# A routed two-pass expert network around attention: routing from the transposed input alone, statistics taken behind the gathers

**Profiler page.** How to read it: one execution, slowest core, us unless ns; L and a number is a source line. 1 busy time by engine, 2 the same in 40 slices (tenths; PEclk the granted TensorE clock), 3 DMA queues, 4 the chain that set the end, 5 groups by cost and what they waited for, 6 DMA issues and landing times.

```text
span 660.1 us, 14782 instructions
## 1 busy us (share of the span) xinstructions
PE 606.1 (92%) x4554; PEld 583.1 (88%) x4555; DVE 433.3 (66%) x1100; ACT 418.6 (63%) x943; POOL 275.5 (42%) x279
## 2 busy tenths in 40 slices
PE   7847899999999999978999998689999999999993
PEld 6835899999999999967998897489999999999993
DVE  1565585866767768637788868458575786676841
ACT  1653666767766877636777775287468668576740
POOL 1226324454454761333243422343446465445122
PEclk9997799999999999989999998699999999999997
DMA  9983333325335433137112022332343352433000
GB/s 288 373 324 106 142 98 109 118 101 183 101 103 165 123 114 123 57 90 246 43 56 100 33 100 100 134 118 98 103 162 90 125 174 59 155 113 98 25 19 19
DMA packets 35131, 80.65 MB, mean 122 GB/s; under 512 B 8964, under 2 KB 23436, under 8 KB 29952
## 3 DMA queue, kind: packets, MB, share of 16 engines
q1 hardware_dynamic: 26368, 63.13, 28.9%
q0 software_dynamic: 8704, 16.79, 8.0%
HBM read 61.16 MB, written 23.74 MB: 129 GB/s over the span
## 4 chain that ended last, share of the span: by engine, by line
PE 77%; DVE 8%; ACT 5%; DMA 4%; issue 3%; POOL 1%; DVEq 0%; ACTq 0%; POOLq 0%; SPq 0%
PE bank L1241 23%; PE bank L1242 23%; PE bank L1243 23%; PE bank L1246 4%; ACT shapes L528 2%; DMA xe<-xg,row_idx 1%; DMA xg<-xe 1%; ACT xe L545 1%; PE bank L1256 1%; PE bank L1317 1%; DVE at_lo L844 1%; DMA xg<-xe,row_idx 1%; PE bank L1473 1%; DVE w1l L882 1%; POOL xe L444 0%
## 5 line engine op out<-in xcount | busy, mean ns | idle before, releaser
L545 ACT ACTIVATE xe<-bank,b1s 128x256 f32<-128x256 f32 (+1 forms) x256 | 126.8, 495 | 98.9 <-PE bank L1243 98.3
L917 DVE TENSOR_TENSOR lo_part<-xe,hi_part 128x256 fp32r<-128x256 f32 (+1 forms) x256 | 111.6, 453 | 99.8 <-ACT hi_part L551 99.8
L1241 PE MATMUL bank<-w2h,hi_part 128*128 128x256 f32 (+1 forms) x584 | 165.9, 284 | 0.9 <-DVEq L949 0.9
L1242 PE MATMUL bank<-w2l,hi_part 128*128 128x256 f32 (+1 forms) x584 | 165.1, 283 | 0.0
L1243 PE MATMUL bank<-w2h,lo_part 128*128 128x256 f32 (+1 forms) x584 | 164.6, 282 | 0.0
L1241 PE MATMUL bank<-zth,w1h 128*128 128x256 f32 (+1 forms) x512 | 154.7, 302 | 6.1 <-DVE ztl L908 6.1
L1243 PE MATMUL bank<-zth,w1l 128*128 128x256 f32 (+1 forms) x512 | 153.6, 300 | 0.0
L1242 PE MATMUL bank<-ztl,w1h 128*128 128x256 f32 (+1 forms) x512 | 153.1, 299 | 0.0
L450 POOL DMA_INDIRECT xe<-xg,row_idx x96 | 118.9, 1239 | 41.5 <-issue 28.4
L551 ACT CAST hi_part<-xe 128x256 fp32r<-128x256 f32 (+1 forms) x256 | 110.4, 431 | 12.8 <-ACT xe L545 2.3
L1241 PEld LDWEIGHTS bank<-w2h,hi_part 128*128 128x128 f32 (+1 forms) x584 | 108.8, 186 | 1.9 <-issue 1.1
(11 more groups left out here) (170 smaller groups left out, 1019.3 us busy)
## 6 DMA issues: line engine op xcount, KB each, us to landing
raw<-w SPq DMA_DIRECT2D x31, 1024.0 KB, 5.2
xg<-xe SPq DMA_DIRECT2D x7, 1072.0 KB, 5.1
arena<-x_t SPq DMA_DIRECT2D x16, 256.0 KB, 4.2
xe<-x SPq DMA_DIRECT2D x8, 512.0 KB, 6.0
out<-xe SPq DMA_DIRECT2D x8, 512.0 KB, 2.9
xe<-xg SPq DMA_DIRECT2D x7, 512.0 KB, 6.8
xe<-b SPq DMA_DIRECT2D x16, 128.0 KB, 3.1
xe<-xg,row_idx POOLq DMA_INDIRECT x96, 3.8
```

The costliest lines, as they stand in the source:

```text
L545: s_.activation(h, bank[2 + i % 4][:, 0:c1 - c0], ACT.Gelu, bias=b1s[:, x.b, f:f + 1]).then_inc(e_g, 1)
L917: v_.tensor_tensor(hl[:, f, c0:c1], hbuf[:, i % NH, 0:c1 - c0], hh[:, f, c0:c1].bitcast(F32), ALU.subtract).then_inc(e_hl, 1)
L1241: t_.matmul(o, ah, bh, start=first, stop=False)
L1242: t_.matmul(o, ah, bl, start=False, stop=False)
```

**Timings so far.**

| what | value |
|---|---|
| measured time | 661.41 us (660.03 to 663.04) |
| the profiled execution: own time, span | 661.85 us, 660.1 us |
| PE busy | 606.1 us (92%) |
| VectorE busy | 433.3 us (66%) |
| ScalarE busy | 418.6 us (63%) |
| GpSimd busy | 275.5 us (42%) |
| chain that ended last | PE 77%, DVE 8%, ACT 5%, DMA 4%, issue 3% |
| moved by DMA | 80.65 MB |

**Computes.**

```python
# x: (8, 512, 256) fp32, 4096 tokens; 8 experts, capacity 641 tokens each
def ffn(x, wg, W1, b1, W2, b2):
    scores = softmax(x @ wg)               # (4096, 8)
    top1 = argmax(scores);  w = scores[top1]
    rank = position of the token among those of its expert
    valid = rank < capacity
    h = gelu(gathered @ W1[e] + b1[e])      # exact gelu, 256 -> 1024
    y = h @ W2[e] + b2[e]                   # 1024 -> 256
    return where(valid, y of the token's slot, 0) * w
x = x + 0.5 * ffn(layernorm(x), ...)
x = x + attn(layernorm(x), ...)             # q, k, v, per-head coefficient, Wo
x = x + 0.5 * ffn(layernorm(x), ...)        # same weights as in the first pass
```

**Change tried.** Routing needs only which logit is greatest, so it runs on the transposed input alone. The differences of the logits (margins) go to a small table `lgt`. Experts 0 and 1 of the first pass gather rows from the input `x` and margins from `lgt`; experts from 2 on gather from `xl`, into which both are copied behind the first gathers. Mean, deviation and weight are worked out for the gathered slots, an expert ahead; the weight comes from a tanh. The first pair of turns is written out apart from the loop, and some work on attention weights moves into it. The logits' matmuls have 96 columns instead of 10, and TensorE has some more filling matmuls.

```diff
+WIDE = 96
@@ SyncE
-            def rows(c):
-                sp.dma_start(xe[:, tiles(c), 0:D], x_rows[:, tiles(c)]).then_inc(s_x[c], 16)
+            def margins(n):
+                t0, w = groups(n)
+                sp.wait_ge(rt_pick, picked(n, 2))
+                sp.dma_start(lgt_rows[:, t0:t0 + w, :], dl0[:, t0:t0 + w, :]).then_inc(s_lg, 16)
...
                 if ffn == 0:
                     weights1(Turn(0, 0, 1))
+                    for c in range(0, C, 2):
+                        part = slice(TC * c, TC * c + 2 * TC)
+                        sp.dma_start(xl_rows[:, part, 0:D], x_rows[:, part]).then_inc(s_copy, 16)
+                        sp.dma_start(xl_rows[:, part, D:VW], lgt_rows[:, part]).then_inc(s_copy, 16)
+                    weights2(Turn(0, 0, 1), w2_first)
@@ GpSimd
+                table, width = (xg, ROW) if n == 1 else (xl, VW) if e >= EC else (x, D)
...
+            def slots_rstd(e, gi):
+                t0, t1 = GROUPS[gi][2:]
+                pool.wait_ge(e_ve, 2 * e + gi + 1)
+                v = xs[:, e % 2, t0:t1, RSTD]
+                g_.tensor_tensor(v, v, half[:, 0:t1 - t0], ALU.pow).then_inc(e_rs, 1)
...
-                pool.wait_ge(s_xg, 16 * (PN, PN + NG)[ffn])
+                if ffn == 0:
+                    for j in range(SURE):
+                        gather(0, 0, j)
+                    slots_rstd(0, 0)
+                    for j in range(SURE, ST):
+                        gather(0, 0, j)
+                    pool.wait_ge(s_lg, 16 * PN)
+                    for j in range(ST // 2):
+                        gather_margins(0, j)
+                    slots_rstd(0, 1)
+                    for j in range(ST // 2, ST):
+                        gather_margins(0, j)
                     for j in range(ST):
-                        gather(ffn, e, j)
+                        gather(0, 1, j)
+                    slots_rstd(1, 0)
+                    for j in range(ST // 2):
+                        gather_margins(1, j)
+                    pool.wait_ge(s_copy, 16 * C)
@@ ScalarE
-            for g in range(PN):
-                for c in (2 * g, 2 * g + 1):
-                    if c != C - TWIN:
-                        row_variance(g, c)
-                if 1 <= g <= KD:
-                    w1_hi(Turn(0, 0, 0), g - 1)
-                router_exp(g)
+            def slots_tanh(x):
+                act.wait_ge(e_od, x.g + 1)
+                s_.activation(odds[:], odds[:], ACT.Tanh, scale=0.5).then_inc(e_th, 1)
...
-                    for k in range(KD):
-                        w2_hi(first, k, w2_first)
...
                 gelu(first, 0, range(7, 8))
+                if ffn == 0:
+                    for k in range(KD):
+                        w2_hi(first, k, w2_first)
...
                     slots_hi(y, 0)
-                    w2_hi(y, 0)
+                    staged = w2_first if head else raw2
+                    w2_hi(y, 0, staged)
...
+                    if head:
+                        act.wait_ge(p_w, 1)
+                        s_.copy(wqh[:], shifted[:, :, 0:2 * D])
+                        s_.copy(wvh[:, :, 0:D], shifted[:, :, 2 * D:3 * D]).then_inc(p_hi, 1)
+                    if ffn == 0:
+                        slots_tanh(y)
@@ VectorE
+            def slots_stats(x, gi):
+                b, (t0, t1) = x.b, GROUPS[gi][2:]
+                landed(x, gi)
+                for j in range(t0, t1):
+                    v_.bn_stats(stats[:, j - t0, :], xs[:, b, j, 0:D]).then_inc(e_st, 1)
+                dve.wait_ge(e_st, ST * x.g + t1)
+                dve.sem_inc(e_sd, 1)
+                for j in range(t0, t1):
+                    v_.bn_aggr(xs[:, b, j, MEAN:RSTD + 1], stats[:, j - t0, :]).then_inc(e_ag, 1)
+                dve.wait_ge(e_ag, ST * x.g + t1)
+                v = xs[:, b, t0:t1, RSTD]
+                v_.tensor_scalar(v, v, EPS, None, ALU.add).then_inc(e_ve, 1)
+            def slots_margins(x, table):     # odds = margins * rstd
+            def slots_weights(x):            # five small operations: weight from the tanh
...
-                    slots_z(y, 1)
-                    w2_lo(y, 0)
-                    hidden(y, 0, range(0, 3))
+                    if ffn == 0:
+                        slots_stats(y, 1)
+                        w2_lo(y, 0, staged)
+                        hidden(y, 0, range(0, 3))
+                        slots_z(y, 1, ffn)
...
+                    if ffn == 0:
+                        slots_margins(y, e_lg if head else None)
                     hidden(y, 0, range(3, 6))
                     result(x, 3)
+                    if ffn == 0 and z:
+                        slots_stats(z, 0)
                     hidden(y, 0, range(6, 8))
+                    if ffn == 0:
+                        slots_weights(y)
@@ TensorE
-                        q = t_.matmul(logits_ps(m)[:, 2 * (u % TC) + i, :], xt[u % NX][:, k, i * P:(i + 1) * P],
-                                      wgc[:, k, :], start=(k == 0), stop=(k == KD - 1))
+                        q = t_.matmul(logits_wide(u, i), xt[u][:, k, i * P:(i + 1) * P],
+                                      wgw[:, k, :], start=(k == 0), stop=(k == KD - 1))
...
+            def busy(n):
+                for _ in range(n):
+                    t_.matmul(bank[3][:, 0:P], ones_f[:], ones_f[:], start=True, stop=True)
...
+            slot_rows(PN - 3)
+            busy(12)
+            counts(PN - 1)
             slot_rows(PN - 2)
-            counts(PN - 1)
+            busy(6)
             slot_rows(PN - 1)
...
-                warm_up((WARM, 14)[ffn], 7)
+                warm_up((18, 14)[ffn], 7)
```

More of the change, by code:

```diff
@@ L83, in __init__ @@
         self.e = 2 * i + b
+        self.closing = isinstance(i, int) and self.e == E - 1
         self.n = i + E // 2 * ffn
@@ L88, in turns, with pair @@
 def turns(ffn, engine):
-    with engine.Fori(0, E // 2 - 1) as i:
-        yield Turn(ffn, i, 0), Turn(ffn, i, 1), False
-        yield Turn(ffn, i, 1), Turn(ffn, i + 1, 0), False
+    def pair(i, head):
+        yield Turn(ffn, i, 0), Turn(ffn, i, 1), Turn(ffn, i + 1, 0), head
+        yield Turn(ffn, i, 1), Turn(ffn, i + 1, 0), Turn(ffn, i + 1, 1), False
+    if ffn == 0:
+        yield from pair(0, True)
+    with engine.Fori(1 - ffn, E // 2 - 1) as i:
+        yield from pair(i, False)
     i = E // 2 - 1
-    yield Turn(ffn, i, 0), Turn(ffn, i, 1), False
-    yield Turn(ffn, i, 1), Turn(ffn + 1, 0, 0), True
+    yield Turn(ffn, i, 0), Turn(ffn, i, 1), None, False
+    yield Turn(ffn, i, 1), Turn(ffn + 1, 0, 0), None, False
 def tile_at(ffn, e, p):
@@ L107, in groups, with picked @@
     return (PG * n, PG) if n < PN else LATE[n - PN]
-def variances(c):
-    return TC * (c - (c > C - TWIN))
+def picked(n, i):
+    return CHOOSE * min(n, PN) + PICK * max(n - PN, 0) + i
 def due(piece, s):
@@ L198, in macaron @@
         ob = cut(arena, 4 * D).rearrange("p (t d) -> p t d", t=4)
-        xt = [arena[:, i * KD * 2 * P:(i + 1) * KD * 2 * P].rearrange("p (k n) -> p k n", k=KD) for i in range(NX)]
+        dl0 = arena[:, 0:T * E].rearrange("p (t e) -> p t e", t=T)
         w2_first = arena[:, 0:FB * D]
@@ L212, in macaron @@
         hbuf, zs, b2s, ro, xb = lend(NH, HW), lend(ST - GA, D), lend(2, D), lend(NRO, ROW), lend(2, D)
+        xt_w = KD * 2 * P
+        xt = [lent[:, u * xt_w:(u + 1) * xt_w].rearrange("p (k n) -> p k n", k=KD) for u in range(U)]
+        wgw = lent[:, U * xt_w:U * xt_w + KD * WIDE].rearrange("p (k n) -> p k n", k=KD)
         def cut_r(t, a, n):
@@ L230, in logits_ps, with logits_wide @@
         def logits_ps(n):
-            return bank[6 + n % 2][:, 0:PG * LW].rearrange("p (t e) -> p t e", t=PG)
+            return bank[6 + n % 2][:, 0:PG * E].rearrange("p (t e) -> p t e", t=PG)
+        def logits_wide(u, i):
+            a = (2 * (u % TC) + i) * E
+            return bank[6 + u // TC % 2][:, a:a + WIDE]
         def ranks_ps(n):
@@ L312, in transposed @@
             def transposed(u):
-                after(sp, r_lg, u - NX + 1)
-                sp.dma_start(xt[u % NX], x_t[bass.ds(u * P, P)].rearrange("p (k n) -> p k n", k=KD)).then_inc(s_xt[u % NX], 16)
-            def rows(c):
-                sp.dma_start(xe[:, tiles(c), 0:D], x_rows[:, tiles(c)]).then_inc(s_x[c], 16)
-            transposed(0)
+                sp.dma_start(xt[u], x_t[bass.ds(u * P, P)].rearrange("p (k n) -> p k n", k=KD)).then_inc(s_xt[u], 16)
             sp.dma_start(wgs[:], wg).then_inc(s_wg, 16)
-            for u in range(1, NX):
+            for u in range(U):
                 transposed(u)
-            for c in range(3):
-                rows(c)
             def weights1(x):
@@ L344, in keep @@
                 t0, w = groups(n)
-                sp.wait_ge(rt_pick, PICK * (n + 1))
+                sp.wait_ge(rt_pick, picked(n + 1, 0))
                 sp.dma_start(xg_rows[:, t0:t0 + w], xe[:, t0:t0 + w, :]).then_inc(s_xg, 16)
[L348 to L355, removed]
+            def margins(n):
```

(113 more changed lines are left out.)

201 lines of the change are left out of this document (105 added, 96 removed).

**After the run.** About level: a run takes 0.43% more time than it did.

The changed kernel took 662.82 us (median of 20 runs, 659.42 to 666.51), the kernel before in the same series 660.62 us (657.84 to 663.04). The ratio is 1.0043, with a 95% interval of 1.0022 to 1.0063. Single runs of one kernel lie up to 7 us apart; the profiled run after was one of the longer ones (665.17 us), so differences between two traces are good to some 2 us, and the ratios of the medians decide.

A forecast was written before the change was run, and what follows sets the result against it. Bound by the routing chain, then the first expert's start, with TensorE gapless from 74 us: 9 to 10 us gained, some 2 us given back, net about 8 us, so 653.5 us, between 646 and 663.

The forecast's parts named there:

- a gain of 9 to 10 us at the start: Before the expert turns: first layer some 5 us earlier, plus 4 us back from TensorE's gap and slow clock.
- most hides, some 2 us of waits may show: First pass, eight experts: added VectorE work mostly hides, giving back some 2 us.
- 4.5 us an expert: First pass: about 4.5 us more VectorE work for each expert, from six statistics and small weight operations, eight times.
- 51 busy us in 60: First pass: VectorE, busy 42.7 of 60 us before, would be at about 51.
- 5 us to the first layer-one block: Path to the first layer: 5 + 1.9 + 2.5 - 2.5 - 2, some 5 us earlier than 62.2.
- The store of the table (5.08 us): Ahead of the first gathers: they no longer wait for the routed rows to be written out, 5.08 us.
- the weight casts: On ScalarE: 1.89 us of weight casts leave the stretch ahead of the first layer.
- 2 to 3 us sooner: End of routing: without row loads and 28 variances on ScalarE, the last group follows the logits, 2 to 3 us.
- TensorE kept busy: Behind the first layer: filling TensorE during routing and moving casts and attention weights brings back 4 us of gap and slow clock.
- The rival named for a slower result: First turns: 8.7 MB table copy, 23 us, delays second expert's weights; TensorE stands over 10 us; about 668 us; slower: 0.17.
- The busier VectorE: Part of the slower case: VectorE's added first-pass work, counted with the copy's delay towards about 668 us.

The follow-up runs named there:

- The order alone: Changed kernel with the power on GpSimd kept and tiles 2 to 5 normalized directly behind their statistics; 659.18 us, ratio 1.0008 to the kernel before.

**Why the prediction was wrong.**

The forecast was 653.5 us, a gain of 9 to 10 us at the start less 2 us given back. The kernel went from 660.62 to 662.82 us, ratio 1.0043 (1.0022 to 1.0063).

**Main cause.** The change won 19.4 us by the time the queue of expert turns begins (73.85 to 54.44 us) and then lost 24.9 us up to the attention. The largest part, 13.6 us, was lost in the six intervals between the first scatters of experts 1 and 7 (158.6 to 172.2 us), where each expert's tiles 2 to 5 must pass statistics on VectorE, a power on GpSimd (1.94 us in the turn read) and back to VectorE, and the normalization was put behind a weight remainder and three hidden blocks to cover that trip. It started 4.7 us behind the statistics' start, and TensorE stood 1.2 to 1.8 us at the transposes of each turn. These waits come to 9.7 of the 13.6 us, and TensorE was busy 3.8 us longer beside them. With the power left out and the normalization directly behind the statistics, same VectorE work, the intervals fell to 160.9 us and the kernel took 649.14 us (ratio 0.9848, 0.9806 to 0.9891), 13 us less than with the change. That run also lost the power from the start's path; of its gain some 3.5 to 4.8 us come from there (first block of tiles 2 to 5 at 50.95 us with the power alone left out and at 49.65 us with both edits, against 54.44), and 11.3 us in the traces from the six intervals.

**The step that failed: "most hides, some 2 us of waits may show".** The added VectorE work was forecast well (4.5 us an expert; 23.3 us more busy time in six intervals, 3.9 each), and VectorE was not full: 135.9 of 172.2 us. (The forecast's 51 busy us in 60 are also a slip, as 4.5 us in each turn of 26.4 us make 53 out of 42.7; it was 44.7 in that stretch.) But 2 us of waits were allowed for eight experts, and the six intervals alone grew by 13.6. The forecast took a share of busy time for the thing that bounds. What counted was what stands between an expert's gathered rows and the transposes in TensorE's queue. With the same VectorE work (135.0 and 135.2 us busy) and no power, the six intervals took 160.9 or 168.3 us by the place of the normalization alone.

**Volume, order or power.** Leaving out all slot work brought the six intervals to 158.8 us, hardly better than keeping the statistics in the better place without the power (160.9). The order alone gave 169.0 us and 659.18 us in all, since VectorE then stood 1.2 to 1.6 us for GpSimd in each turn; the power alone left out gave 168.3 us and 660.41 us. Only both together gave the time back.

**The start was mis-sized: 5 us to the first layer-one block, and 9 to 10 in all, against 18.0 and 19.4 us.** The store of the table (5.08 us) and the weight casts left the path as forecast. The logits were forecast to end with the loads and variances, 2 to 3 us sooner, and their wider matmuls stood in the sum at nothing. In fact TensorE ran 10-column matmuls at the lower of its two clock levels: 32 instructions took 7.02 us in the kernel before, 32 of 96 columns took 3.65 us after (from 15.85 us on; the change's logits too ran at the lower level up to 12.8 us). With 8 columns put back alone, the index table came 11.0 us later (44.08 against 33.10 us), the first layer-one block at 55.15 us, 7.1 us ahead of the kernel before where 5 were forecast, and the kernel took 674.31 us, 11 us more. Turning "TensorE kept busy" into a gain at the first turn only, by its granted clock of 0.78 to 0.82, missed that the routing itself was slow; the column of granted clocks shows 1.00 in that stretch in both kernels, and only the instructions' durations tell the level. The Trainium skill, page "TensorE: Matmul & The Clock Gate", Part 1, has 1.2 GHz as the default state and 2.4 GHz behind sustained activity. The two levels agree with the traces: in the kernel before, weight loads took 330 ns from 62.2 to 66 us, where the granted clock was 0.50, and 188 ns from 66.3 to 69 us, where it was 1.00; between 10 and 96 columns the matmuls got 1.9 times as fast. That TensorE was busy for 7.00 of 7 us from 13 to 20 us in the kernel before, and its weight loads stayed at 333 ns up to 37 us, does not agree with it, and there the measurement decides.

**The rival named for a slower result was the copy of the input table, with 668 us, and it was not the cause.** Gathered rows of expert 1 did land only 6.31 us after issue while it ran. But with the copy made during routing and the next weights loaded early, VectorE had these rows at 64.17 instead of 64.42 us, and the kernel took 661.08 us (ratio 1.0009, 0.9984 to 1.0034), and the pass ended 1.1 us earlier in the traces. The first interval between experts became 4.5 us shorter and the next 3.7 us longer. The busier VectorE, which the rival counted beside the copy, did matter, by the order of its work.

**Left open.** 12.7 us were lost ahead of the first scatter of expert 1 (55.9 against 43.2 us from the queue's beginning; TensorE idle for 9.7 of them). The waits there end at normalized tiles (4.54 us at 64 us) and at ScalarE (2.38 us at 101 us). GpSimd issued 18 gathers, with two powers among them, between 34 and 64 us, with the rows of expert 1 behind the margins of expert 0; VectorE stood 3.44 us for these rows, up to 64.42 us. That queue is the likeliest cause of the first wait, argued from the trace and not tried; the powers in it are the smaller part, as the wait was still 3.4 us without them. Without power and with the better order this stretch was still 53.2 us.

**What to carry to other kernels.**

Before hiding new work beside a saturated TensorE, follow one dependency through each engine that it crosses and compare its end with the moment at which TensorE's queue asks for it; VectorE's busy share, 79% here (135.9 of 172.2 us), says nothing of that. A round trip to another engine is paid in the place it forces on what follows, so try the trip and the order together: each alone gave 0.35% here, with intervals that overlap the change's, and both 1.95%. And compare matmul durations between stages, since here matmuls of 8 or 10 columns ran the whole routing at the lower clock level while the column of granted clocks read 1.00.

**What the runs showed that was not expected.**

- Columns that nobody reads made the kernel faster: matmuls of 96 columns instead of 8 were worth 11 us of the whole (674.31 against 662.82 us), each weight load taking 192 instead of 333 ns.
- The power over 128x4 values on GpSimd took 1.94 us in the turn read, though its median over both shapes was 1.09 us.
- TensorE's gaps of 1 to 2 us cost more than their length: in the six intervals it idled 9.9 us and was also 3.75 us longer busy (162.35 against 158.60 us), with a granted clock of 0.98 for the stretch. The clock is not all of it: with the order alone changed it read 1.00, and TensorE was still 2.6 us longer busy (161.19 us).
- An early copy removed half of TensorE's idle time in the first turns (9.7 to 4.9 us) but the granted clock of the stretch was 0.88 instead of 0.94, and about 1 us was left at the end of the pass. The rows that TensorE waited for came only 0.25 us sooner.
